# Message passing on one core: add and low part in alternating halves, attr_lo two groups ahead, W1's low part on VectorE

## Chip, core and metric

One core of a Trainium2 chip. The metric is device time in microseconds of one execution; the kernel before takes 548.85 us, the median of three runs (546.45 to 549.13).

## What is computed

One graph layer over 1250 nodes of 512 features and 20000 edges that are sorted by their target. Cut to what matters:

```python
h0 = relu(layernorm(x))
msg = relu(h0[src] + (edge_attr @ W_edge + b_edge))          # 20000 x 512
aggr = segment_sum(msg, dst)
h = (1 + eps) * h0 + aggr
h = gelu(layer_norm(h @ W1 + b1, g1, be1))                    # 512 -> 1024
h = gelu(layer_norm(h @ W2 + b2, g2, be2))                    # 1024 -> 512
h = layer_norm(h0 + h, gA, bA)
out = x + layer_norm(h + gelu(h @ M1) @ M2, gB, bB)
```

## The kernel before

Products are in float32 accuracy by three products of rounded operands: each operand is split into a high part (rounded by ScalarE) and a low part (the difference), and `three` (L1152) adds low x high, high x low and high x high.

**The edge stage**, some 30 to 294 us of the span, walks over 40 groups of four tiles of 128 edges (the last has one tile), two tiles to a pair. For each group:

- SyncE loads edge attributes, two groups at a time (`refill_attr`, L399), into a ring of six groups; a refill waits until the second pair of a group four before has been embedded. The last four transfers of the stage are W1 in four chunks of 512 KB (`load_w1`, L385), all behind the last refill (L405).
- GpSimd gathers the source rows of each tile from a table in HBM by an indirect DMA (L506), 157 in a row; `rows` holds three groups, so that a gather may run up to six pairs ahead of the addition that frees its place (L505). Behind them stand the four subtractions that make W1's low part (L509 to L513).
- ScalarE makes `attr_hi` three groups ahead (`split_attr`, L578), the high part of each message `msg_hi` (`message_high`, L684), and the one-hot matrices that select a window of 128 nodes. After the groups 35 to 38 it also copies one chunk of W1 (`w1_high`, L593).
- PE embeds a pair (`embed`, L1158) into one of three pairs of PSUM banks: two matmul passes in full float32 for the second tile, `three` for the first, which needs `attr_lo`. It then adds the messages to their window by one-hot products (`scatter_last`, L1218). Where a group's edges reach over a second window, `scatter_extra` (L1187) first visits the first window and opens the next; it waits for the low parts of both pairs.
- VectorE adds embedding and gathered rows (`add_rows`, L963: `z`, 128x1024, from PSUM and SBUF) and makes the message's low part (`msg_low`, L971: from `z` and `msg_hi`, both in SBUF), and `attr_lo` (`split_attr`, L880).

Nothing reorders this: each engine works through its instructions in the written order, and waits at semaphores. On VectorE, `group` (L976) writes for group g: add of pair 0, `attr_lo` of group g+1, low part of pair 0 of group g-1, add of pair 1, low part of pair 1 of g-1. On PE, `step` (L1228) writes for group g: embedding of pair 1 of g+1, the scatter of pair 0 of g-1 (ahead of it the second window's part), embedding of pair 0 of g+2, the scatter of pair 1 of g-1. An embedding waits for `attr_lo` of its group and for the add three pairs back, whose banks it takes. An add waits for its gathered rows and its embedding.

At the stage's end VectorE copies the last window out of PSUM (L996); the first node stage begins: PE transposes, ScalarE and VectorE split the transposed tile (`lhs_low`, L1001), and PE multiplies with W1 (`product`, L1281), after all four chunks of W1's low part (L1330).

## Time and profile before

| | us |
|---|---|
| timed runs, median (lowest, highest) | 548.85 (546.45, 549.13) |
| profiled execution, its own time | 551.03 |
| its span, first to last instruction | 549.2 |
| PE busy | 479.2 (87%) |
| VectorE busy | 397.7 (72%) |
| ScalarE busy | 307.9 (56%) |
| GpSimd busy | 309.7 (56%) |
| mean granted TensorE clock | 0.955 |

An engine's busy time is the union of its instructions; on VectorE and ScalarE neighbours overlap by a little, so the distance between two starts tells what one costs in a row. The time ahead of an instruction stands in brackets behind its row with what ended it; "issue" there is a wait for nothing that the profile shows. A TensorE clock of 1.0 is 2.4 GHz and 0.5 is 1.2 GHz.

### The profile page before, as it was taken

How to read it: one execution, taken by the hardware profiler on the slowest of the kernel's cores; microseconds unless marked ns; L12 is line 12 of the kernel's file. 1: busy time of each engine (PE TensorE's matmuls, PEld its weight loads, DVE VectorE, ACT ScalarE, POOL GpSimd, SP SyncE). 2: the span in 40 equal slices, each digit the busy share in tenths (PEclk: the TensorE clock that was granted, in tenths of full speed). 3: DMA queues.
4: the chain of work that ended last, by engine and by line, in shares of the span. 5: the costliest groups of instructions: out<-in, count | busy, mean ns of one | idle time of the engine just before them, and what ended most of it. 6: DMA issues, size and time to landing. Idle time of an engine off the chain costs nothing.

```text
span 549.2 us, 7371 instructions
## 1 busy us (share of the span) xinstructions
PE 479.2 (87%) x1969; PEld 360.3 (66%) x1969; DVE 397.7 (72%) x568; ACT 307.9 (56%) x588; POOL 309.7 (56%) x295
## 2 busy tenths in 40 slices
PE   1266699993999999996978999999999997999994
PEld 0134367662666666674646888888888887888883
DVE  6963799872979898875893577778999844562475
ACT  3483578671888797876672555556665565013000
POOL 4577688785788888888831345434663541330152
PEclk9978799997899999997989999999999997999998
DMA  8667667776777667778503733143541140130122
GB/s 284 237 203 235 187 200 229 228 221 191 205 223 210 207 212 225 207 232 304 149 2 136 249 99 112 76 162 92 168 153 52 46 117 19 38 110 6 38 78 76
DMA packets 31420, 85.39 MB, mean 155 GB/s; under 512 B 4592, under 2 KB 4928, under 8 KB 31360
## 3 DMA queue, kind: packets, MB, share of 16 engines
q0 software_dynamic: 12560, 41.17, 25.6%
q1 hardware_dynamic: 17984, 42.74, 23.0%
q10 hardware_dynamic: 816, 0.77, 0.5%
q8 instruction: 27, 0.44, 0.3%
q14 instruction: 33, 0.27, 0.2%
HBM read 72.07 MB, written 5.24 MB: 141 GB/s over the span
## 4 chain that ended last, share of the span: by engine, by line
PE 58%; issue 11%; DVE 10%; POOL 10%; DMA 7%; ACT 2%; another core or an unknown queue 1%; SPq 0%; POOLq 0%; DVEq 0%; ACTq 0%
PE ps_t L1179 10%; PE ps_u L1154 9%; PE ps_u L1155 9%; PE ps_u L1156 9%; POOL rows L506 8%; PE ps_u L1164 4%; PE ps_t L1155 4%; PE ps_t L1156 4%; PE ps_t L1154 4%; DVE msg_lo L973 3%; DMA rows<-gather_table,src_idx 3%; PE ps_t L1164 3%; PE ps_t L1278 2%; DVE z L968 2%; DMA xin<-in_x 2%
## 5 line engine op out<-in xcount | busy, mean ns | idle before, releaser
L506 POOL DMA_INDIRECT rows<-gather_table,src_idx x157 | 189.1, 1204 | 58.6 <-issue 47.6
L688 ACT ACTIVATE msg_hi<-z 128x1024 fp32r<-128x1024 f32 (+1 forms) x79 | 83.0, 1050 | 63.1 <-DVE z L968 41.7
L973 DVE SCALAR_TENSOR_TENSOR msg_lo<-z,msg_hi 128x1024 fp32r<-128x1024 f32 (+1 forms) x79 | 104.3, 1323 | 0.0
L517 POOL TENSOR_TENSOR var_eps<-mv,eps_t 128x1 f32<-128x1 f32 x40 | 21.4, 536 | 135.4 <-ACT squares L746 70.7
L968 DVE TENSOR_TENSOR z<-ps_u,rows 128x1024 f32<-128x1024 f32 (+1 forms) x53 | 64.2, 1211 | 39.5 <-issue 27.4
L1164 PE MATMUL ps_u<-we_raw,attr_raw 128*128 128x512 f32 x104 | 56.2, 622 | 21.3 <-DVE attr_lo L883 17.0
L1179 PE MATMUL ps_t<-msg_lo,onehot 128*128 128x512 f32 x157 | 66.5, 423 | 0.0
L1154 PE MATMUL ps_u<-w_hi,lhs_lo 128*128 128x512 f32 x160 | 64.6, 404 | 1.1 <-DVE lhs_lo L1009 1.1
L1156 PE MATMUL ps_u<-w_hi,lhs_hi 128*128 128x512 f32 x160 | 63.0, 393 | 0.0
L1155 PE MATMUL ps_u<-w_lo,lhs_hi 128*128 128x512 f32 x160 | 62.8, 393 | 0.0
L1179 PE MATMUL ps_t<-msg_hi,onehot 128*128 128x512 f32 x157 | 62.0, 395 | 0.0
L616 ACT ACTIVATE apart<-iota,neg_rel_last 128x128 f32<-128x128 f32 x160 | 50.5, 387 | 0.0
L1164 PE MATMUL ps_t<-we_raw,attr_raw 128*128 128x512 f32 x52 | 29.8, 657 | 20.4 <-DVE attr_lo L883 15.5
L1154 PE MATMUL ps_u<-we_hi,attr_lo 128*128 128x512 f32 x53 | 43.6, 823 | 0.8 <-DVE attr_lo L883 0.8
L526 POOL TENSOR_TENSOR w_lo<-w_raw,w_hi 128x512 f32 (+1 forms) x24 | 32.6, 1361 | 19.7 <-ACT w_hi L736 15.0
L968 DVE TENSOR_TENSOR z<-ps_t,rows 128x1024 f32<-128x1024 f32 x26 | 31.8, 1221 | 16.2 <-issue 13.3
L1154 PE MATMUL ps_u<-ff_in_hi,w_lo 128*128 128x512 f32 (+1 forms) x96 | 35.9, 374 | 3.7 <-ACT ff_hi L798 3.7
L1164 PEld LDWEIGHTS ps_u<-we_raw,attr_raw 128*128 128x128 f32 x104 | 20.4, 199 | 27.9 <-DVE we_lo L878 17.9
L746 ACT ACTIVATE squares<-work,neg_shift 128x512 f32<-128x512 f32 (+1 forms) x30 | 25.9, 863 | 22.3 <-DVE neg_mean L1034 22.2
L1039 DVE SCALAR_TENSOR_TENSOR work<-ps_u,b 128x1024 f32<-128x1024 f32 (+1 forms) x20 | 19.1, 956 | 25.8 <-PE ps_u L1156 25.3
L797 ACT ACTIVATE ff_full<-ps_u 128x512 f32<-128x512 f32 (+1 forms) x24 | 12.6, 525 | 43.9 <-PE ps_u L1156 38.1
L1102 DVE TENSOR_TENSOR ff_lo<-ff_full,ff_hi 128x512 fp32r<-128x512 f32 (+2 forms) x24 | 17.2, 724 | 26.4 <-ACT ff_hi L798 26.3
(155 smaller groups left out, 1087.9 us busy)
## 6 DMA issues: line engine op xcount, KB each, us to landing
attr_raw<-in_attr_t SPq DMA_DIRECT2D x20, 512.0 KB
w_raw<-in_W SPq DMA_DIRECT2D x24, 256.0 KB, 3.2
tile_in<-mid SPq DMA_DIRECT2D x10, 512.0 KB, 3.8
res<-in_x SPq DMA_DIRECT2D x20, 256.0 KB, 2.7
xin<-in_x SPq DMA_DIRECT2D x5, 512.0 KB, 7.7
gather_table<-tab SPq DMA_DIRECT2D x5, 512.0 KB, 3.0
out<-work SPq DMA_DIRECT2D x10, 256.0 KB, 2.0
rows<-gather_table,src_idx POOLq DMA_INDIRECT x157
```

What stands on the lines that cost most here:

```text
L506: g.indirect_dma_start(rows[:, group.r, e % TPG, :], None, gather_table[:, :], bass.IndirectOffsetOnAxis(src_idx[:, e:e + 1].bitcast(u32), ...
L526: g.tensor_tensor(w_lo[1 - s % 2][:, cols], w_raw[:, p, :], w_hi[1 - s % 2][:, cols].bitcast(f32), ALU.subtract).then_inc(w_lo_done, 1)
L616: last = a.activation(apart[:, e, :], iota[:, 0:P], ACT.Square, bias=neg_rel_last[:, ds(g.gr, 1), e:e + 1].rearrange("p a e -> p (a e)"))
L688: a.activation(pair(msg_hi, g, p), summed(g, p), ACT.Relu).then_inc(msg_hi_done, 1)
L746: a.activation(squares[:, first:first + width], x, ACT.Square, bias=neg_shift[:, slot:slot + 1], scale=float(width) ** -0.5, accum_out=mv[ ...
L968: v.tensor_tensor(summed(g, p), embedded(g, p), rows[:, g.r, 2 * p:2 * p + g.in_pair(p), :].rearrange("p a d -> p (a d)"), ALU.add).then_i ...
L973: v.scalar_tensor_tensor(pair(msg_lo, g, p), summed(g, p), 0.0, pair(msg_hi, g, p).bitcast(f32), ALU.max, ALU.subtract).then_inc(msg_lo_do ...
L1154: t.matmul(o, lhs[1][cols], rhs[0][rcols], start=first, stop=False)
L1155: t.matmul(o, lhs[0][cols], rhs[1][rcols], start=False, stop=False)
L1156: return t.matmul(o, lhs[0][cols], rhs[0][rcols], start=False, stop=last)
L1164: t.matmul(o[:, D:2 * D], attr_raw[:, g.k, (2 * p + 1) * P:(2 * p + 2) * P], we_raw[:, :], start=True, stop=True)
L1179: last = t.matmul(summed_in(bank), selection[:, e, :], m[:, g.r, e * D:(e + 1) * D], start=False, stop=(e == end and m is msg_hi), skip_gr ...
```

## The change

Three things are moved or cut in pieces; no other arithmetic is done.

1. `add_rows` and `msg_low` work on one tile of a pair (128x512) at a time, and VectorE takes an add's half and a low part's half in turns. The waits stand ahead of a pair's first half, and the second half tells the others.
2. `attr_lo` gets a ring of three groups instead of two, and is made two groups ahead, between the halves of pair 0 and pair 1. It waits in addition for the embedding three groups back, whose place it takes.
3. W1's four loads stand singly behind four earlier refills; ScalarE copies the chunks after the groups 33 to 36; the four subtractions move from GpSimd to VectorE: two behind the stage's last low part, one behind the last window's copy, one between the first two `lhs_low`. PE waits for each chunk in its first product instead of for all of them ahead of it.

```diff
-        attr_lo = sb("attr_lo", [P, 2, SPLIT], f32r, edge)
+        attr_lo = sb("attr_lo", [P, RING, SPLIT], f32r, edge)
...
             for m in range(ATTR_PAIRS, NG // 2):
                 refill_attr(m, m % ATTR_PAIRS)
-            for c in range(W1_CHUNKS):
-                load_w1(c)
+                if m >= NG // 2 - W1_CHUNKS - 2 and m < NG // 2 - 2:
+                    load_w1(m - (NG // 2 - W1_CHUNKS - 2))
...
-            for c in range(W1_CHUNKS):
-                cols = slice(c * W1_COLS, (c + 1) * W1_COLS)
-                pool.wait_ge(w_hi_done, c + 1)
-                g.tensor_tensor(w_lo[0][:, cols], w1_raw[:, cols], w_hi[0][:, cols].bitcast(f32),
-                                ALU.subtract).then_inc(w_lo_done, 1)
...
-                c = gr - (NG - 1 - W1_CHUNKS)
+                c = gr - (NG - 3 - W1_CHUNKS)
                 if 0 <= c < W1_CHUNKS:
                     w1_high(c)
...
                 dve.wait_ge(attr_hi_done, g.gr + 1)
-                v.tensor_tensor(by_pair(attr_lo[:, g.q, :]), apart_tiles(attr_raw[:, g.k, :]), by_pair(attr_hi[:, g.r, :].bitcast(f32)),
+                if not zero(g.gr, RING - 1):
+                    dve.wait_ge(emb_done[1], g.gr - RING + 1)
+                v.tensor_tensor(by_pair(attr_lo[:, g.r, :]), apart_tiles(attr_raw[:, g.k, :]), by_pair(attr_hi[:, g.r, :].bitcast(f32)),
...
+            split_attr(fixed(1))
+
+            def half(t, a):
+                return t[:, a * D:(a + 1) * D]
+
+            def add_rows(g, p, a):
+                if a == 0:
+                    dve.wait_ge(rows_in[g.slot(p)], 32 * g.lap + 16 * g.in_pair(p))
+                    dve.wait_ge(emb_done[p], g.gr + 1)
+                    if not zero(g.gr, 1):
+                        dve.wait_ge(msg_lo_done, 2 * g.gr + p + 1 - ZRING)
+                add = v.tensor_tensor(half(summed(g, p), a), half(embedded(g, p), a), rows[:, g.r, 2 * p + a, :], ALU.add)
+                if a == g.in_pair(p) - 1:
+                    add.then_inc(z_done, 1)
+
+            def msg_low(g, p, a):
+                if a == 0:
+                    dve.wait_ge(msg_hi_done, 2 * g.gr + p + 1)
+                low = v.scalar_tensor_tensor(half(pair(msg_lo, g, p), a), half(summed(g, p), a), 0.0,
+                                             half(pair(msg_hi, g, p), a).bitcast(f32), ALU.max, ALU.subtract)
+                if a == g.in_pair(p) - 1:
+                    low.then_inc(msg_lo_done, 1)
 
             def group(g):
-                add_rows(g, 0)
-                if not (isinstance(g.gr, int) and g.gr + 1 >= NG):
-                    split_attr(g.next(1))
-                if not zero(g.gr):
-                    msg_low(g.next(-1), 0)
-                if g.pairs == 2:
-                    add_rows(g, 1)
-                if not zero(g.gr):
-                    msg_low(g.next(-1), 1)
+
+                for p in range(2):
+                    for a in range(2):
+                        if p < g.pairs and a < g.in_pair(p):
+                            add_rows(g, p, a)
+                        if not zero(g.gr):
+                            msg_low(g.next(-1), p, a)
+                    if p == 0 and g.gr + 2 < NG:
+                        split_attr(g.next(2))
...
+            def w1_low(c):
+                cols = slice(c * W1_COLS, (c + 1) * W1_COLS)
+                dve.wait_ge(w_hi_done, c + 1)
+                v.tensor_tensor(w_lo[0][:, cols], w1_raw[:, cols], w_hi[0][:, cols].bitcast(f32),
+                                ALU.subtract).then_inc(w1_lo_done, 1)
+
+            w1_low(0)
+            w1_low(1)
...
             dve.wait_ge(acc_done, 2)
             alone(dve)
+            w1_low(2)
...
-            for p in range(2):
-                lhs_low(0, p, p)
+            lhs_low(0, 0, 0)
+            w1_low(3)
+            lhs_low(0, 1, 1)
...
                     for k in range(KT[s]):
+                        if s == 0 and zero(i) and c == 0:
+                            pe.wait_ge(w1_lo_done, k + 1)
...
-                pe.wait_ge(w_lo_done, W1_CHUNKS + CHUNKS * s)
+                if s:
+                    pe.wait_ge(w_lo_done, CHUNKS * s)
```

VectorE in the middle of the edge stage, one group before (z is the sum of embedding and rows, ps_u1 and ps_t1 are the embedding's banks):

```order
L968 TENSOR_TENSOR z<-ps_u1,rows 128x1024
L883 TENSOR_TENSOR attr_lo<-attr_raw,attr_hi 128x256
L973 SCALAR_TENSOR_TENSOR msg_lo<-z,msg_hi 128x1024
L968 TENSOR_TENSOR z<-ps_t1,rows 128x1024
L973 SCALAR_TENSOR_TENSOR msg_lo<-z,msg_hi 128x1024
```

and now:

```order
L970 TENSOR_TENSOR z<-ps_u1,rows 128x512
L977 SCALAR_TENSOR_TENSOR msg_lo<-z,msg_hi 128x512
L970 TENSOR_TENSOR z<-ps_u1,rows 128x512
L977 SCALAR_TENSOR_TENSOR msg_lo<-z,msg_hi 128x512
L880 TENSOR_TENSOR attr_lo<-attr_raw,attr_hi 128x256
L970 TENSOR_TENSOR z<-ps_t1,rows 128x512
L977 SCALAR_TENSOR_TENSOR msg_lo<-z,msg_hi 128x512
```

Four wide instructions have become eight narrow ones (the last two, the second halves of pair 1, are left out), and attr_lo, now of the group after the next, has moved from behind the first add to behind pair 0's low part.

VectorE at the end of the edge stage, before:

```order
L968 TENSOR_TENSOR z<-ps_u0,rows 128x512
L973 SCALAR_TENSOR_TENSOR msg_lo<-z,msg_hi 128x1024 x2
L973 SCALAR_TENSOR_TENSOR msg_lo<-z,msg_hi 128x512
L290 TENSOR_LOAD plan
L996 REGISTER_ALU
L996 ISA
L996 COPY acc<-ps_t0 128x512
L1009 TENSOR_TENSOR lhs_lo0<-ps_t0,lhs_hi0 128x512
L1009 TENSOR_TENSOR lhs_lo1<-ps_t1,lhs_hi1 128x512
```

and now (w_lo0 is W1's low part):

```order
L970 TENSOR_TENSOR z<-ps_u0,rows 128x512
L977 SCALAR_TENSOR_TENSOR msg_lo<-z,msg_hi 128x512 x5
L1002 TENSOR_TENSOR w_lo0<-w1_raw,w_hi0 128x1024 x2
L290 TENSOR_LOAD plan
L1011 REGISTER_ALU
L1011 ISA
L1011 COPY acc<-ps_t0 128x512
L1002 TENSOR_TENSOR w_lo0<-w1_raw,w_hi0 128x1024
L1025 TENSOR_TENSOR lhs_lo0<-ps_t0,lhs_hi0 128x512
L1002 TENSOR_TENSOR w_lo0<-w1_raw,w_hi0 128x1024
L1025 TENSOR_TENSOR lhs_lo1<-ps_t1,lhs_hi1 128x512
```

Two of W1's subtractions stand ahead of the closing copy, one ahead of the first lhs_lo and one ahead of the second.

SyncE's transfers in the edge stage, before (w_raw stands for the place that W1 is loaded to):

```order
L381 DMA attr_raw<-in_attr_t 128x1024
L394 DMA gather_table<-tab 128x2x512 x5
L381 DMA attr_raw<-in_attr_t 128x1024 x19
L388 DMA w_raw<-in_W 128x1024 x4
L418 DMA tile_in<-acc 128x512
```

and now:

```order
L394 DMA gather_table<-tab 128x2x512 x5
L381 DMA attr_raw<-in_attr_t 128x1024 x14
L388 DMA w_raw<-in_W 128x1024
L381 DMA attr_raw<-in_attr_t 128x1024
L388 DMA w_raw<-in_W 128x1024
L381 DMA attr_raw<-in_attr_t 128x1024
L388 DMA w_raw<-in_W 128x1024
```

The four loads have moved from behind the last refill to behind the 14th to 17th of the 19 behind the table.

## Rows read from the trace of the kernel before

**Rows 1.** Busy us by stretch: length, then PE, PEld, DVE, ACT, POOL, clock, DMA, GB/s.
```profile
42.00:60.00 18.00, 9.86 (x30) 6.05 (x28) 6.54 (x8) 5.22 (x10) 12.07 (x12) 0.89 0.70 214
60.00:123.00 63.00, 60.39 (x209) 40.67 (x210) 57.21 (x58) 49.67 (x100) 50.51 (x42) 0.95 0.71 219
123.00:136.00 13.00, 4.84 (x18) 3.02 (x16) 2.36 (x2) 2.67 (x5) 8.42 (x9) 0.82 0.71 203
136.00:244.00 108.00, 106.38 (x381) 72.98 (x382) 94.41 (x95) 87.53 (x181) 85.93 (x68) 0.97 0.70 209
251.20:255.30 4.10, 0.00 (x0) 0.00 (x0) 3.55 (x4) 1.88 (x3) 3.19 (x4) 0.86 1.04 406
255.40:261.00 5.60, 5.60 (x11) 3.79 (x12) 3.67 (x4) 5.14 (x11) 4.69 (x4) 0.50 0.66 198
...
282.00:285.30 3.30, 0.09 (x1) 0.00 (x0) 3.30 (x4) 3.30 (x7) 2.55 (x1) 0.94 0.02 5
285.40:288.30 2.90, 2.90 (x7) 2.32 (x8) 2.90 (x3) 2.90 (x7) 1.39 (x2) 0.50 0.01 3
```

**Rows 2.** Timeline of VectorE, one group: start, us, instruction, [idle before, what ended it].
```profile
90.47 1.23 DVE L968 TENSOR_TENSOR z<-ps_u,rows 128x1024 f32<-128x1024 f32 x1
91.61 0.42 DVE L883 TENSOR_TENSOR attr_lo<-attr_raw,attr_hi 128x256 fp32r<-128x256 f32 x1
91.94 1.22 DVE L973 SCALAR_TENSOR_TENSOR msg_lo<-z,msg_hi 128x1024 fp32r<-128x1024 f32 x1
...
94.21 1.22 DVE L973 SCALAR_TENSOR_TENSOR msg_lo<-z,msg_hi 128x1024 fp32r<-128x1024 f32 x1
```

**Rows 3.** Timeline of PE: the first matmuls of two embeddings, two pairs apart.
```profile
88.66 1.02 PE L1164 MATMUL ps_u<-we_raw,attr_raw 128*128 128x512 f32 x2
...
93.60 1.02 PE L1164 MATMUL ps_t<-we_raw,attr_raw 128*128 128x512 f32 x2
```

**Rows 4.** Groups by line, GpSimd, 27 to 272: busy us, mean ns, idle before.
```profile
L506 POOL DMA_INDIRECT rows<-gather_table,src_idx x157 | 189.1, 1204 | 58.6 <-issue 47.6 <-DVE z L968 5.9 <-DMA gather_table<-tab 5.1
```

**Rows 5.** Timeline of GpSimd: two gathers.
```profile
93.15 0.94 POOL L506 DMA_INDIRECT rows<-gather_table,src_idx  x1 [0.30 <-issue]
94.40 1.85 POOL L506 DMA_INDIRECT rows<-gather_table,src_idx  x1 [0.30 <-DVE z L968]
```

**Rows 6.** Timeline of VectorE: the two longest waits.
```profile
57.63 1.23 DVE L968 TENSOR_TENSOR z<-ps_t,rows 128x1024 f32<-128x1024 f32 x1 [7.16 <-issue]
...
136.01 1.23 DVE L968 TENSOR_TENSOR z<-ps_u,rows 128x1024 f32<-128x1024 f32 x1 [10.47 <-issue]
```

**Rows 7.** Timeline of PE around them: an embedding's last matmul, two embeddings' first.
```profile
43.74 0.39 PE L1156 MATMUL ps_t<-we_hi,attr_hi 128*128 128x512 f32 x1
...
61.51 1.22 PE L1164 MATMUL ps_t<-we_raw,attr_raw 128*128 128x512 f32 x1 [5.31 <-DVE attr_lo L883]
...
137.62 1.22 PE L1164 MATMUL ps_t<-we_raw,attr_raw 128*128 128x512 f32 x1 [9.78 <-DVE attr_lo L883]
```

**Rows 8.** Timeline of VectorE at the edge stage's end.
```profile
251.28 1.23 DVE L968 TENSOR_TENSOR z<-ps_u,rows 128x1024 f32<-128x1024 f32 x1 [4.54 <-DMA rows<-gather_table,src_idx]
...
270.02 6.41 DVE L973 SCALAR_TENSOR_TENSOR msg_lo<-z,msg_hi 128x1024 fp32r<-128x1024 f32 x1
...
283.48 0.68 DVE L968 TENSOR_TENSOR z<-ps_u,rows 128x512 f32<-128x512 f32 x1
284.08 6.70 DVE L973 SCALAR_TENSOR_TENSOR msg_lo<-z,msg_hi 128x1024 fp32r<-128x1024 f32 x3
294.16 0.69 DVE L996 COPY acc<-ps_t  x1 [3.39 <-PE ps_t L1179]
296.23 1.29 DVE L1009 TENSOR_TENSOR lhs_lo<-ps_t,lhs_hi 128x512 fp32r<-128x512 f32 x2 [1.38 <-ACT lhs_hi L725]
```

**Rows 9.** Timeline of SyncE's queue: the four loads of W1.
```profile
241.68 2.19 SPq L388 DMA_DIRECT2D w_raw<-in_W  x4
```

**Rows 10.** Timeline of GpSimd behind the last gather: two subtractions for W1.
```profile
270.60 4.73 POOL L512 TENSOR_TENSOR w_lo<-w_raw,w_hi 128x1024 fp32r<-128x1024 f32 x2
```

More of the change, by code:

```diff
@@ L961, in _ @@
             dve.wait_ge(rel_ready, 1)
-            def add_rows(g, p):
-                dve.wait_ge(rows_in[g.slot(p)], 32 * g.lap + 16 * g.in_pair(p))
-                dve.wait_ge(emb_done[p], g.gr + 1)
-                if not zero(g.gr, 1):
-                    dve.wait_ge(msg_lo_done, 2 * g.gr + p + 1 - ZRING)
-                v.tensor_tensor(summed(g, p), embedded(g, p),
-                                rows[:, g.r, 2 * p:2 * p + g.in_pair(p), :].rearrange("p a d -> p (a d)"), ALU.add).then_inc(z_done, 1)
@@ L989, in _ @@
             for p in range(fixed(NG - 1).pairs):
-                msg_low(fixed(NG - 1), p)
+                for a in range(fixed(NG - 1).in_pair(p)):
+                    msg_low(fixed(NG - 1), p, a)
+            def w1_low(c):
[5 more added lines that the diff above has]
+            w1_low(1)
             hi = window(plan_words(ENG.DVE, NG, LATE + 2)[0])
@@ L1164, in embed @@
                     t.matmul(o[:, D:2 * D], attr_raw[:, g.k, (2 * p + 1) * P:(2 * p + 2) * P], we_raw[:, :], start=True, stop=True)
-                three(o[:, 0:D], (attr_hi[:, g.r, :], attr_lo[:, g.q, :]), (slice(None), slice(p * P, (p + 1) * P)),
+                three(o[:, 0:D], (attr_hi[:, g.r, :], attr_lo[:, g.r, :]), (slice(None), slice(p * P, (p + 1) * P)),
                       (we_hi, we_lo), (slice(None), slice(0, D)), True, True).then_inc(emb_done[p], 1)
@@ L1340, in _ @@
             turn(2, 2, 0)
-            pe.wait_ge(w_lo_done, W1_CHUNKS + CHUNKS * 2)
+            pe.wait_ge(w_lo_done, CHUNKS * 2)
             pe.wait_ge(lhs_lo_done, 2 * NT + 2)
```

10 lines of the change are left out of this document (3 added, 7 removed).

## The prediction

> **What bounds the kernel now.** Read first the busy times by stretch [rows 1]: in 60:123 PE is busy 60.39 of 63.0 us, in 136:244 106.38 of 108.0. There the edge stage goes at PE's pace. It stands still in four places: 42:60 (9.86 of 18.0 busy), 123:136 (4.84 of 13.0), 251.2:255.3 (0.00) and 282:285.3 (0.09). Read next one group on the two engines that share the pace. On VectorE the add into z begins at 90.47, attr_lo at 91.61 (pitch 1.14, though the add lasts 1.23: neighbours overlap), the first msg_lo 0.33 later [rows 2]. Four of 1.14 and an attr_lo of 0.33 make 4.89 us of work. PE starts an embedding at 88.66 and the one two pairs later at 93.60: 4.94 us [rows 3]. So VectorE has 0.05 us to spare in a plain group. In 136:244, which holds 19 groups, some with a second window, PE needs 106.4 / 19 = 5.60.
>
> GpSimd issues 157 gathers of 1204 ns on average [rows 4]. Undisturbed, one takes 0.94; the one at 94.40 met a msg_lo that had begun at 94.21 [rows 2] and took 1.85: it ended 0.94 after that msg_lo [rows 5]. The Trainium skill says otherwise in one place ("SBUF — State Buffer", § Who interferes with whom: the two-input form takes only the shared read interface, and descriptor generation needs the write interface, marked as inferred). By that the gathers would gain nothing from halves, and the sum would be 1 us higher; the row decides against it.
>
> The two long stalls: the add at 57.63 waited 7.16, that at 136.01 10.47, put down to nothing that the profile shows [rows 6]. For the first, the embedding that it adds to ended at 44.13 by PE's record [rows 7]. I can name no cause. Nothing in the change touches that embedding, so I keep both stalls and price their absence as a rival.
>
> At the end the add at 251.28 waited 4.54 for gathered rows, the msg_lo at 270.02 took 6.41 us instead of 1.22, and three from 284.08 took 6.70 [rows 8]. Beside the first lie the four W1 loads, issued in a row from 241.68 [rows 9]; beside the second GpSimd's two W1 subtractions at 270.60 [rows 10]. After both, PE's granted clock was 0.50, its 1.2 GHz level, for 5.6 and 2.9 us [rows 1].
>
> **The change part by part.** The sum is made against the profiled execution, 551.03 us (span 549.2). The median of the timed runs is 548.85, 2.2 lower; that is taken off at the end.
>
> *W1's loads, spread over four earlier refills.* In the row of four they held the gathers, VectorE and then PE: 4.1 us idle and half of 5.6 at the lower clock, 6.9 together [rows 1]. Each now follows one refill of the same size in a stretch where PE sets the pace and the gathers are up to six pairs ahead, which is what hides it. I take 6.0 of it as won; bounds 0 (each load holds the gathers as the row of four did) and 6.9. SP's queue: a load stands ahead of the next refill, which waits for groups still to come, so SP has time. ScalarE's copies of W1 move two groups earlier, the same count.
>
> *W1's low part from GpSimd to VectorE.* PE's wait in 282:285.3 (3.2) and half of 2.9 at the lower clock, 4.65 in all, follow from the drawn-out msg_lo instructions. With GpSimd idle by then, what is next late is the msg_lo half that the last second window waits for, still the last of its group: I take 3.5 (bounds 1.5 and 4.65). The four subtractions, 1.14 each like the msg_lo of the same width, must be paid on VectorE: two lie in the 3.39 us that it waits before the closing copy at 294.16, the third in the 1.38 before lhs_lo at 296.23 [rows 8], the fourth ahead of the second lhs_lo, while PE is in its first product. Cost 0; with that cover gone 1.14 for the fourth, 4.6 for all.
>
> *attr_lo two groups ahead.* After each long stall PE's next embedding waited for attr_lo, by 5.31 and 9.78 us [rows 7], since attr_lo stands behind the late add. Moved ahead of it, at the first stall what is next late is the add at 57.63, done at 58.86: 61.51 - 58.86 = 2.6. At the second, the sum that this embedding waits for was long done, so PE does it within the stall: between 0 and half a group, 2.5; I take 1.4. Together 4.0 (bounds 0 and 5.1). In the stretches where PE is busy without a break it brings nothing. The new waits: attr_lo for ScalarE's attr_hi of two groups on (a rival below), with the second add behind it on VectorE, GpSimd's row buffers and PE's next embedding behind that; and for an embedding three groups back, long done.
>
> *Halves.* The one row of half width, the add at 283.48, is followed 0.60 later by the next, though it lasts 0.68 [rows 8]: two halves cost 1.20 against 1.14. Four instructions of a group become eight: 4 x 0.06 = 0.24, VectorE's group 4.89 + 0.24 = 5.13, now over PE's 4.94. It is paid where no second window holds PE: some 13 groups x 0.19 = +2.5. Bounds: 0, and 40 x 0.24 = +9.6. The Trainium skill speaks against halves ("VectorE: DVE Perf Modes", § The TRN2 errata): a fixed cost per instruction, 58 cycles in its formula, 60 ns by its 0.96 GHz. By that an estimate of 4 x 0.060 = 0.24 per group, the row's own figure.
>
> What halves give back: a gather waits out at most a half, 0.6 where it was 1.14, and the pattern half add, half msg_lo leaves it a free slot every 1.2 us, about a gather's own pitch (0.94 and 0.3 to the next). That ends the waits for gathered rows in 60:123, where PE lacks 2.6 us in all: -1.0 (bounds 0 and -2.6). In 136:244 it gives nothing.
>
> The sum: -6.0 - 3.5 - 4.0 - 1.0 + 2.5 = -12.0; 551.0 - 12.0 = 539.0 profiled, 537 for the median. With the terms nearer their bounds 530 to 544. All behind the closing copy at 294.16 stays as it is.
>
> **The rivals.**
> *The long stalls go.* They are 18.0 - 9.9 and 13.0 - 4.8, 16.3 us of idle PE. Were they a matter of when engines meet, the new order could lose one or both. For it: nothing in the program needs them. Against: PE's instructions there are the same in the same order. Both gone: 537 - 16.3 + 4.0 (the attr_lo term lies in them) = 525; one: 531; with the restart at the lower clock saved too, down to 518.
>
> *attr_lo's new wait.* attr_hi is the last but the plan's events in ScalarE's group, and ScalarE is busy 49.67 of 63.0 and 87.53 of 108.0 us [rows 1], about 4 us of a plain group. If it comes late, VectorE halts with the second add behind it. Against: the 0.9 us of 4.94 that ScalarE has left. If it failed by 0.25 us in each of 40 groups, +10: 547, no change.
>
> *Slower: halves that don't overlap.* Evidence for the pitch of 0.60 is one row. If an add from PSUM and a msg_lo from SBUF in turns can't begin before the other is done, a half costs its full 0.68: 8 x 0.68 + 0.33 = 5.77 a group. Against PE's 5.60 that is +3.2 over the 19 groups of 136:244, against 4.94 in some 17 plain ones +14.1, so 17.3 in place of 2.5: 537 + 14.8 = 552. It decides from a pitch of 0.67, where the sum is nothing. For it: VectorE has almost no slack. Against: whole instructions of both kinds overlap today by 0.09. The same page and section gives about 150 cycles as the measured fixed term of a lone instruction. By that a half would be an estimate of (150 + 512) / 0.96 = 690 ns, and this rival would hold; the row's duration is near that figure, its pitch is not.
>
> *The loads take back what they gave.* If each W1 load holds the gathers by a quarter of 6.9, the first term is 0: 543.
>
> **How the numbers follow.** The forecast 0.58 (with the loads' rival, inside its own range of 530 to 544); the stalls go 0.20 (518 to 531); attr_lo's wait 0.10 (544 to 550); halves that don't overlap 0.12 (550 to 560). A measurement of this kernel tells about 0.5% from no change, 546.1 to 551.6. Faster 0.58 + 0.20 + 0.02 = 0.80; within 0.09 (most of attr_lo's wait, the edge of the last); slower 0.11. The range leaves out the slower rival and the far end of the vanished stalls: 517 to 549.
>
> **What would show it.** Right: no VectorE instruction over 1.5 us after 265; no gap of PE over 2 us between 240 and the closing copy; halves 0.60 apart; gathers near 1.0 us on average; GpSimd done with them well before its 270.6 of now; the two stalls still there, PE's embedding after each beginning before the next group's first add. Wrong: halves 0.68 apart or VectorE busy without a break; idle time ahead of attr_lo put down to attr_hi; a stall in a new place or none; rows landing late near four refills; PE waiting in its first product for W1.

## The result: 558.6 us, 1.7% slower

The changed kernel takes 558.62 us, the median of ten runs (554.03 to 564.87), against 548.75 for the kernel before beside it (545.01 to 553.58, ten runs). The ratio is 1.0167, its 95% interval 1.0126 to 1.0207. Ratios, here and below, leave out the executions that took over 1.5% more than the fastest of their kernel; medians keep them. The forecast was 537, the range 517 to 549: the sign was wrong and the range missed it by 10 us. The profiled execution takes 560.95 us, its span 559.1; before these were 551.03 and 549.2.

The loss lies in the edge stage. VectorE's closing copy starts at 306.83 instead of 294.16 [rows 8], 12.7 later; behind it 252.3 us are left instead of 255.0 (250.0 to 253.1 in the profiles of all experiments but e9, which has 255.8; e2, whose node stages are those of before, has 252.5, so the 2.8 us are not the change's). Some 10 of the 12.7 are waits of VectorE ahead of z. The view of waits groups them by what ended them: total us, how often, the longest. Before, from 30 to 310:

```profile
DVE z L968 <- issue: 40.8, 13, 10.5
DVE z L968 <- DMA rows<-gather_table,src_idx: 14.4, 11, 4.5
```

and after:

```profile
DVE z L970 <- issue: 61.4, 16, 7.3
DVE z L970 <- DMA rows<-gather_table,src_idx: 3.9, 3, 1.5
```

Waits for rows fell by 10.5 us. Waits for nothing that the profile shows rose by 20.6. VectorE's busy time in the stage is nearly the same, 205.0 and 206.9 us: the halves add 39 x 0.24 = 9.4 and W1 2.4, and the drawn-out instructions of [rows 8] lose 5.2 and 3.7 (the last of the three is of half width).

### The profile page after: what moved, and what is told of

Read it like the earlier page. It is cut to its first block, busy times and chain, and to the rows that moved or that the text cites. A ratio compares the mean times of both kernels' runs of the same rounds, so it can differ in the third digit from the quotient of the medians.

```text
span 559.1 us, 7568 instructions
## 1 busy us (share of the span) xinstructions
PE 479.3 (86%) x1969; PEld 357.4 (64%) x1969; DVE 402.0 (72%) x728; ACT 308.2 (55%) x588; POOL 267.3 (48%) x291
## 4 chain that ended last, share of the span: by engine, by line
PE 59%; DVE 20%; issue 12%; DMA 3%; POOL 2%; ACT 1%; another core or an unknown queue 1%; DVEq 1%; SPq 0%; POOLq 0%; ACTq 0%
PE ps_t L1196 12%; PE ps_u L1171 8%; PE ps_u L1172 8%; PE ps_u L1173 8%; DVE msg_lo L977 6%; PE ps_u L1181 5%; DVE z L970 5%; PE ps_t L1171 4%; PE ps_t L1172 4%; PE ps_t L1173 4%; PE ps_t L1181 2%; DVE work L1040 2%; DMA xin<-in_x 2%; PE ps_t L1190 2%; PE ps_t L1295 1%
## 5 line engine op out<-in xcount | busy, mean ns | idle before, releaser
L506 POOL DMA_INDIRECT rows<-gather_table,src_idx x157 | 158.5, 1009 | 101.7 <-DVE z L970 52.8
L977 DVE SCALAR_TENSOR_TENSOR msg_lo<-z,msg_hi 128x512 fp32r<-128x512 f32 x157 | 107.0, 683 | 0.0
L970 DVE TENSOR_TENSOR z<-ps_u,rows 128x512 f32<-128x512 f32 x105 | 71.8, 686 | 43.1 <-issue 40.4
L1181 PE MATMUL ps_u<-we_raw,attr_raw 128*128 128x512 f32 x104 | 57.2, 633 | 27.6 <-DVE attr_lo L880 16.9
L1172 PE MATMUL ps_u<-w_lo,lhs_hi 128*128 128x512 f32 x160 | 62.8, 393 | 0.0
L1196 PE MATMUL ps_t<-msg_hi,onehot 128*128 128x512 f32 x157 | 62.8, 400 | 0.0
L970 DVE TENSOR_TENSOR z<-ps_t,rows 128x512 f32<-128x512 f32 x52 | 35.6, 686 | 22.2 <-issue 21.0
L1171 PE MATMUL ps_u<-we_hi,attr_lo 128*128 128x512 f32 x53 | 43.8, 826 | 0.0
L1171 PE MATMUL ps_u<-ff_in_hi,w_lo 128*128 128x512 f32 (+1 forms) x96 | 34.5, 360 | 3.7 <-ACT ff_hi L793 3.7
L1196 PEld LDWEIGHTS ps_t<-msg_lo,onehot 128*128 128x128 f32 x157 | 30.8, 196 | 9.6 <-issue 2.9
L1196 PEld LDWEIGHTS ps_t<-msg_hi,onehot 128*128 128x128 f32 x157 | 30.5, 194 | 9.3 <-issue 2.7
```

The costliest lines, as they stand in the source:

```text
L506: g.indirect_dma_start(rows[:, group.r, e % TPG, :], None, gather_table[:, :], bass.IndirectOffsetOnAxis(src_idx[:, e:e + 1].bitcast(u32), ...
L970: add = v.tensor_tensor(half(summed(g, p), a), half(embedded(g, p), a), rows[:, g.r, 2 * p + a, :], ALU.add)
L977: low = v.scalar_tensor_tensor(half(pair(msg_lo, g, p), a), half(summed(g, p), a), 0.0, half(pair(msg_hi, g, p), a).bitcast(f32), ALU.max, ...
L1171: t.matmul(o, lhs[1][cols], rhs[0][rcols], start=first, stop=False)
L1172: t.matmul(o, lhs[0][cols], rhs[1][rcols], start=False, stop=False)
L1181: t.matmul(o[:, D:2 * D], attr_raw[:, g.k, (2 * p + 1) * P:(2 * p + 2) * P], we_raw[:, :], start=True, stop=True)
```

## The profile after

First what came as predicted. VectorE's timeline of a group, answering to [rows 2]; halves start 0.60 apart, and the group that begins at 74.65 would be 5.13 long. Then comes a wait of 4 us:

```profile
76.45 0.68 DVE L977 SCALAR_TENSOR_TENSOR msg_lo<-z,msg_hi 128x512 fp32r<-128x512 f32 x1
77.05 0.69 DVE L970 TENSOR_TENSOR z<-ps_u,rows 128x512 f32<-128x512 f32 x1
77.65 0.69 DVE L977 SCALAR_TENSOR_TENSOR msg_lo<-z,msg_hi 128x512 fp32r<-128x512 f32 x1
78.25 0.69 DVE L970 TENSOR_TENSOR z<-ps_u,rows 128x512 f32<-128x512 f32 x1
78.85 0.69 DVE L977 SCALAR_TENSOR_TENSOR msg_lo<-z,msg_hi 128x512 fp32r<-128x512 f32 x1
79.45 0.42 DVE L880 TENSOR_TENSOR attr_lo<-attr_raw,attr_hi 128x256 fp32r<-128x256 f32 x1
83.86 0.69 DVE L970 TENSOR_TENSOR z<-ps_u,rows 128x512 f32<-128x512 f32 x1 [3.99 <-issue]
```

Others like it on the same timeline, answering to [rows 6]:

```profile
61.63 0.69 DVE L970 TENSOR_TENSOR z<-ps_u,rows 128x512 f32<-128x512 f32 x1 [7.34 <-issue]
...
106.07 0.69 DVE L970 TENSOR_TENSOR z<-ps_t,rows 128x512 f32<-128x512 f32 x1 [4.31 <-issue]
...
128.28 0.69 DVE L970 TENSOR_TENSOR z<-ps_u,rows 128x512 f32<-128x512 f32 x1 [3.98 <-issue]
```

61.63, 83.86, 106.07, 128.28: one every 22.2 us, that is every seven pairs (3.5 x 5.13 + 4.2); behind them the waits come 11.7 to 22.4 us apart. PE's timeline shows what the add at 83.86 waits for: the embedding whose last matmul starts at 77.23. PE itself goes on without a break until it runs out of work at 83.49:

```profile
77.23 0.40 PE L1173 MATMUL ps_u<-we_hi,attr_hi 128*128 128x512 f32 x1
...
83.10 0.39 PE L1196 MATMUL ps_t<-msg_hi,onehot 128*128 128x512 f32 x1
85.90 2.04 PE L1181 MATMUL ps_u<-we_raw,attr_raw 128*128 128x512 f32 x2 [2.42 <-DVE z L970]
```

So the embedding was over at 77.63 by PE's record and VectorE learned of it 6.2 us later. The trace's record of signals says the same: four signals of PE, of instructions that end at 77.63, 80.10, 81.00 and 82.57, all arrive between 83.78 and 84.01. Signals of no other engine lag like that: of VectorE's and ScalarE's between 40 and 285 us the trace recorded 216 of 381, none of them over 0.1 us behind an end of their instructions; of the 91 of PE, 40 were.

Not all of the sixteen waits for nothing shown are of this kind. At 140.00 the embedding itself was late, behind the matmuls of a second window, and its signal came at once. PE's timeline, then VectorE's:

```profile
132.47 0.79 PE L1196 MATMUL ps_t<-msg_lo,onehot_first 128*128 128x512 f32 x1 [6.12 <-issue]
...
139.50 0.40 PE L1173 MATMUL ps_u<-we_hi,attr_hi 128*128 128x512 f32 x1
```

```profile
140.00 0.69 DVE L970 TENSOR_TENSOR z<-ps_u,rows 128x512 f32<-128x512 f32 x1 [4.09 <-issue]
```

The waits at 173.67, 228.05, 260.13 and 292.23 are like it. Set each wait against the end of the embedding that its add needs: of the 61.4 us, 41.0 lie behind that end and are late signals; before, it was 23.5 of 40.8. So what grew are the late signals, and the two long waits of before were the rarer form of something that now recurs. What GpSimd does around 83.86, on its timeline:

```profile
79.61 1.08 POOL L506 DMA_INDIRECT rows<-gather_table,src_idx  x1 [0.30 <-issue]
80.99 0.94 POOL L506 DMA_INDIRECT rows<-gather_table,src_idx  x1 [0.30 <-issue]
86.02 1.15 POOL L506 DMA_INDIRECT rows<-gather_table,src_idx  x1 [4.09 <-DVE z L970]
```

Fourteen gathers stand between the pause that ends at 63.80 and this one, at a pitch of 1.25 to 1.5 us. GpSimd stops at 81.93, since no row buffer comes free while VectorE waits, and 1.85 us later PE's signals are there; at the eight stalls with late signals from 83 to 280 us the first of these comes 1.1 to 2.1 us behind the last gather, and each of the eight follows 12 or 14 gathers behind GpSimd's last pause of over 2 us. The gathers, answering to [rows 4]:

```profile
L506 POOL DMA_INDIRECT rows<-gather_table,src_idx x157 | 158.5, 1009 | 101.7 <-DVE z L970 52.8 <-issue 44.1 <-DMA gather_table<-tab 4.8
```

1009 ns instead of 1204. A group's four gathers take 4 x (1.01 + 0.30) = 5.2 us, about VectorE's own 5.13; before they took 6.0. GpSimd now waits for VectorE (52.8 us), where before it was mostly behind.

The end of the stage, answering to [rows 8] and [rows 10]:

```profile
300.72 2.36 DVE L1002 TENSOR_TENSOR w_lo<-w_raw,w_hi 128x1024 fp32r<-128x1024 f32 x2
306.83 0.69 DVE L1011 COPY acc<-ps_t  x1 [3.75 <-PE ps_t L1196]
307.66 1.23 DVE L1002 TENSOR_TENSOR w_lo<-w_raw,w_hi 128x1024 fp32r<-128x1024 f32 x1
308.90 0.69 DVE L1025 TENSOR_TENSOR lhs_lo<-ps_t,lhs_hi 128x512 fp32r<-128x512 f32 x1
309.51 1.22 DVE L1002 TENSOR_TENSOR w_lo<-w_raw,w_hi 128x1024 fp32r<-128x1024 f32 x1
```

W1's subtractions cost nothing: VectorE still waits 3.75 us ahead of the copy, and lhs_lo starts 2.07 behind it, as before.

## The experiments

Theory H at the start was only "the halves bring it". It became **theory L**: GpSimd's issuing of gathers without a break holds PE's signals back, and the time in which a VectorE instruction with both inputs in SBUF holds a gather is a break. The times, and the waits on VectorE ahead of z in one profiled execution each (total us, count). The last column is the part of the waits for nothing shown, of those over 0.5 us, that lies over 0.1 us behind the end of the add's embedding by PE's record: signals that came late. The rest lies ahead of that end, where PE itself was late.

| kernel | us | ratio to before, 95% | for nothing shown | for rows | late signals |
|---|---|---|---|---|---|
| before | 548.75 | 1 | 40.8 (13) | 14.4 (11) | 23.5 |
| changed | 558.62 | 1.017 (1.013 to 1.021) | 61.4 (16) | 3.9 (3) | 41.0 |
| e1 halves alone | 563.83 | 1.027 (1.017 to 1.038) | 62.8 (23) | 3.4 (3) | 42.7 |
| e2 attr_lo alone | 552.0 | 1.001 (0.995 to 1.007) | 46.2 (19) | 15.1 (15) | 24.9 |
| e3 W1 alone | 541.95 | 0.988 (0.974 to 1.002) | 43.8 (11) | 11.9 (11) | 26.8 |
| e4 without halves | 548.69 | 1.001 (0.996 to 1.005) | 54.6 (17) | 7.9 (7) | 34.3 |
| e17 halves and W1 | 560.35 | 1.021 (1.013 to 1.029) | 60.5 (24) | 3.4 (3) | 42.7 |
| e5 no gathers | 516.96 | 0.948 (0.937 to 0.958) | none | 5.2 (4) | none |
| e6 half rows | 557.17 | 1.021 (1.010 to 1.033) | 56.5 (15) | none | 40.3 |
| e7 changed, long pauses | 563.33 | 1.027 (1.015 to 1.039) | 20.0 (11) | 47.6 (28) | 9.3 |
| e8 W1 alone, long pauses | 579.56 | 1.065 (1.054 to 1.076) | 1.0 (2) | 84.7 (48) | 0.8 |
| e9 one small break a group | 561.86 | 1.021 (1.012 to 1.029) | 63.5 (17) | 4.4 (4) | 47.1 |
| e10 two small breaks a group | 539.57 | 0.984 (0.975 to 0.993) | 14.9 (9) | 23.1 (18) | 1.1 |
| e11 adds in halves alone | 545.96 | 0.995 (0.991 to 1.000) | 51.1 (12) | 5.1 (4) | 28.3 |
| e12 low parts in halves alone | 544.39 | 0.995 (0.992 to 0.999) | 49.5 (13) | 5.6 (4) | 28.0 |
| e13 three pairs ahead | 546.11 | 1.000 (0.995 to 1.006) | 29.8 (15) | 14.6 (12) | 20.5 |
| e14 four pairs ahead | 556.53 | 1.017 (1.011 to 1.022) | 55.3 (15) | 3.2 (3) | 37.7 |
| e15 W1 alone, three ahead | 540.38 | 0.983 (0.976 to 0.989) | 27.3 (14) | 27.6 (26) | 11.4 |
| e16 three ahead, one break | 549.9 | 1.002 (0.997 to 1.007) | 35.6 (21) | 9.6 (10) | 20.3 |
| e18 gathers cut loose | 693.48 | 1.276 (1.259 to 1.293) | 177.4 (9) | 5.4 (4) | 177.3 |

(The profiled executions took 540.65 us for e13, 543.43 for e16, 536.26 for e10, 555.25 for e2 and 569.22 for e9. Waits put down to "remote", which is as empty, are counted in: 2.5 us in e13, 3.0 in e14, 3.4 in e16, 107.6 in e18. Ratios go by the runs of before made with each kernel, whose medians were 543.3 to 550.3.)

### Which part of the change

Each of the three parts alone, on the kernel before, and then pairs of parts. e1 takes from the change's diff the new `add_rows`, `msg_low` and `group`, with attr_lo one group ahead as before, though behind pair 0's low part. Of this diff and those below only the lines that matter are shown:

```diff
...
+                    if p == 0 and g.gr + 1 < NG:
+                        split_attr(g.next(1))
```

> The kernel before with the halves alone; attr_lo stays one group ahead and W1 as before. Theory H (the halves bring the loss: VectorE's group of 5.13 us passes PE's 4.94 and the waits of about 4 us for nothing the profile shows, some 15 of them in the changed kernel, come with it): 558 to 566 us, such waits every four to five groups, and the four W1 loads and GpSimd's subtractions still cost their 9.5 us. Rival A (attr_lo two groups ahead lets PE run further ahead of VectorE, and the waits come from that): 549 to 553 us, no more long waits than before. Rival W (the spread W1 loads hold gathers or PE): same as rival A, 549 to 553.

e2 takes the ring of three and the new place of attr_lo:

```diff
...
                 add_rows(g, 0)
-                if not (isinstance(g.gr, int) and g.gr + 1 >= NG):
-                    split_attr(g.next(1))
                 if not zero(g.gr):
                     msg_low(g.next(-1), 0)
+                if g.gr + 2 < NG:
+                    split_attr(g.next(2))
```

> The kernel before with attr_lo two groups ahead alone, whole pairs, W1 as before. Theory H: 543 to 549 us, the two long waits of before and few others. Rival A: 555 to 565 us, with waits of about 4 us on VectorE every four to five groups. Rival W: 543 to 549.

e3 takes W1's part:

```diff
-            for c in range(W1_CHUNKS):
-                load_w1(c)
+                if m >= NG // 2 - W1_CHUNKS - 2 and m < NG // 2 - 2:
+                    load_w1(m - (NG // 2 - W1_CHUNKS - 2))
...
```

with the subtractions on VectorE.

> The kernel before with W1's part alone (loads spread, subtractions on VectorE); whole pairs, attr_lo one group ahead. Theory H and rival A: 538 to 544 us, no VectorE instruction over 1.5 us and no wait over 4 us for gathered rows near the end. Rival W: 549 us or more, rows landing late near the four spread loads.

e4 is e2 and e3 together, that is the changed kernel with whole pairs.

> The changed kernel with whole pairs again (attr_lo two groups ahead and W1's part stay). Theory H: 533 to 542 us, at most the two long waits of before. Rival A: 550 to 560 us, waits of about 4 us all along. Rival W: 545 to 552.

e17, run later, is e1 and e3 together: the changed kernel with attr_lo as before.

> The changed kernel with attr_lo one group ahead as before (halves and W1's part stay). If attr_lo two groups ahead costs what it cost on whole pairs (548.7 against 542.0 with W1's part alone): 549 to 554 us. If it costs nothing beside the halves, which bring the long waits anyway: 556 to 561. If it gains its 4 us at the long waits as predicted: 561 to 565.

Measured: e1 563.83, e2 552.0, e3 541.95, e4 548.69, e17 560.35. Rival W falls: W1's part alone does not lose; it gains some 7 us, though its interval reaches just over 1. Theory H holds for the bulk: halves cost 14.5 us alone and 18.4 beside W1's part. Rival A may be half right: attr_lo two groups ahead costs nothing alone, but the medians differ by 6.7 beside W1's part, with 34.3 us of late signals instead of 26.8. The scatter of e3, 539.08 to 548.98 in four executions, leaves that open. Beside the halves it is worth 1.7, about the middle case of e17.

### Is it the gathers, and their bytes?

e5 gathers for three groups alone, whose rows all later groups add; e6 gathers half rows, with as many instructions and descriptors:

```diff
-            for e in range(TILES):
+            for e in range(RING * TPG):
...
```

> The changed kernel with gathers for the first three groups alone; all later groups add the rows that these left (145 of 157 gathers are left out, so the sums are of other rows; every other instruction stays). Theory G (PE's signals reach VectorE late when gather transfers run without a pause for some 10 us, and come through when they stop): no wait of VectorE over 1.5 us for nothing the profile shows behind the fourth group, the edge stage at 5.1 to 5.7 us a group, 500 to 520 us in all. Rival P (the late signals come from the pace of PE and VectorE themselves, GpSimd and the transfers have nothing to do with it): waits of about 4 us every four to five groups as in the changed kernel, 540 to 558.

```diff
-                g.indirect_dma_start(rows[:, group.r, e % TPG, :], None, gather_table[:, :],
+                g.indirect_dma_start(rows[:, group.r, e % TPG, 0:D // 2], None, gather_table[:, :].rearrange("n (h d) -> (n h) d", h=2),
```

> The changed kernel with gathers of half a row (256 of 512 columns, the other half stays zero and the rows are others, so the sums are wrong in both halves); 157 gathers of 128 descriptors as before, half the bytes. Theory G, if the bytes in transfer are what counts: as without gathers, 500 to 525 us. Theory G', if GpSimd's issuing counts and not the bytes: the 4 us waits stay, 545 to 560. Rival P: the same as G', 545 to 560.

Without gathers the same PE and VectorE programs take 516.96 us, and no add waits for nothing shown. The waits of e5 all have a name:

```profile
DVE z L969 <- PE ps_u L1172: 13.8, 6, 3.7
```

Rival P, that PE and VectorE do it between themselves, falls. With half the bytes all stays: 557.17 us, and the gathers still take 1012 ns:

```profile
L509 POOL DMA_INDIRECT rows<-gather_table,src_idx x157 | 158.9, 1012 | 91.6 <-DVE z L973 47.3
```

So it is the gathers, not the bytes that they move. Whether it is GpSimd's issuing or the descriptors, of which e6 has as many as the changed kernel, these two runs don't tell apart.

### Pauses

e7 (on the changed kernel) and e8 (on e3) make GpSimd wait ahead of each eighth gather until the one before has landed:

```diff
+                if e and e % 8 == 0:
+                    last = fixed((e - 1) // TPG)
+                    pool.wait_ge(rows_in[last.slot(1)], 32 * last.lap + 16 * last.in_pair(1))
```

> The changed kernel in which GpSimd, before every eighth gather (each second group), waits until the gather before has landed: a pause of some 2 us in the transfers, so eight gathers take 8 x 1.25 + 2.2 = 12.2 us, 6.1 a group. Theory G: the 4 us waits for nothing the profile shows go, short waits for rows take their place, the edge stage at 5.6 to 6.2 a group instead of 6.6: 527 to 547 us. Rival P: the 4 us waits stay and the pauses come on top: 560 to 575.

> The kernel before with W1's part alone and the same pauses of GpSimd each second group. Theory G: the long waits go, 522 to 538 us against 542 without pauses. Rival P: 542 to 552.

Both came out slower, e8 by far: in time theory G fails, and e7's 563.33 lies in rival P's range. In the trace G's mechanism holds: the late signals fall from 41.0 us to 9.3 and from 26.8 to 0.8. What was wrong is the price. GpSimd's timeline of e7 shows a pause of 4.40 where I had put 2.2:

```profile
65.07 0.95 POOL L509 DMA_INDIRECT rows<-gather_table,src_idx  x1 [0.30 <-issue]
70.42 0.94 POOL L509 DMA_INDIRECT rows<-gather_table,src_idx  x1 [4.40 <-DMA rows<-gather_table,src_idx]
```

Eight gathers then take 8 x 0.95 + 7 x 0.30 + 4.4 = 14.1 us, 7.05 a group, and VectorE waits for rows instead (47.6 and 84.7 us).

### Small breaks

e9 puts one small GpSimd instruction ahead of each fourth gather, e10 two:

```diff
+                if e and e % 4 == 0:
+                    for k in range(2):
+                        g.tensor_tensor(spacer[:, k:k + 1], eps_t[:, 0:1], minus_half[:, 0:1], ALU.add).then_inc(spaced, 1)
+                        pool.wait_ge(spaced, 2 * (e // 4 - 1) + k + 1)
```

> The changed kernel with one small GpSimd instruction (128x1, some 0.54 us and its issue) ahead of every fourth gather; nothing else. Theory L (after 13 or 14 gathers at the free pitch of 1.25 us PE's signals stop reaching VectorE until GpSimd has paused; a wide VectorE instruction with both inputs in SBUF, which holds a gather, is such a pause, and the halves took these pauses away): a break of some 0.8 us in each group lets the signals through, the 4 us waits become rare or go, a group's gathers take 5.8 us: 528 to 545 us. Rival M (what counts is how far the gathers are ahead or how many are in flight, not whether GpSimd pauses): waits as before, 555 to 565.

> The same with two small instructions ahead of every fourth gather, some 1.6 us of break and 6.6 us for a group's gathers. Theory L: no 4 us wait is left, VectorE waits for rows instead, 540 to 555 us. Rival M: 4 us waits stay, 560 to 570.

e9 missed theory L's range and lies in rival M's: the breaks were 0.5 to 0.75 us, and the waits recur as before. e10 took 539.57 us, 1.6% less than the kernel before, by breaks of 0.76 to 1.3 us ahead of the same gathers; of its 14.9 us of waits 1.1 are late signals. GpSimd's timeline of e10; two such instructions take only 0.48 to 0.63 together, and the gather behind them meets VectorE's instructions at another time and is held longer:

```profile
66.24 0.95 POOL L512 DMA_INDIRECT rows<-gather_table,src_idx  x1 [0.30 <-issue]
67.20 0.48 POOL L510 TENSOR_TENSOR spacer<-eps_t,minus_half 128x1 f32<-128x1 f32 x2
67.94 1.41 POOL L512 DMA_INDIRECT rows<-gather_table,src_idx  x1 [0.27 <-issue]
...
73.34 0.63 POOL L510 TENSOR_TENSOR spacer<-eps_t,minus_half 128x1 f32<-128x1 f32 x2
74.24 0.96 POOL L512 DMA_INDIRECT rows<-gather_table,src_idx  x1 [0.27 <-POOL spacer L510]
```

```profile
DVE z L976 <- issue: 14.9, 9, 3.7
DVE z L976 <- DMA rows<-gather_table,src_idx: 23.1, 18, 2.7
```

A group's gathers now take 5.5 to 7.0 us, 6.0 in the middle. That is slower than VectorE needs, and yet the kernel gains 19 us on the changed one.

### Halves of one kind

e11 halves the adds alone, e12 the low parts alone (the other kind over whole pairs):

```diff
-                low = v.scalar_tensor_tensor(half(pair(msg_lo, g, p), a), half(summed(g, p), a), 0.0,
...
+                    v.scalar_tensor_tensor(pair(msg_lo, g, p), summed(g, p), 0.0, pair(msg_hi, g, p).bitcast(f32),
...
```

> The changed kernel with msg_lo over whole pairs again, the add still in halves (both halves, then the msg_lo). Theory L: the whole msg_lo holds gathers for up to 1.9 us as without halves, few 4 us waits: 543 to 552 us. Rival V (VectorE's count of instructions, or its group of over 5 us, brings the waits): 553 to 560, waits every four to five groups.

```diff
-                add = v.tensor_tensor(half(summed(g, p), a), half(embedded(g, p), a), rows[:, g.r, 2 * p + a, :], ALU.add)
...
+                    v.tensor_tensor(summed(g, p), embedded(g, p),
...
```

> The changed kernel with the add over whole pairs again, msg_lo still in halves. Theory L: a gather is held by a half msg_lo for at most 1.2 us, so the waits stay as in the changed kernel: 553 to 562 us. Rival V: as with halved adds alone, since VectorE has as many instructions: equal to that run within 3 us.

e11 came as theory L has it, 545.96. e12 did not: 544.39 where L said 553 to 562, by "at most 1.2 us" for a held gather. On its timelines the halves of a low part follow each other, and gathers begin at their start; one is held for 1.42:

```profile
73.09 1.28 DVE L976 SCALAR_TENSOR_TENSOR msg_lo<-z,msg_hi 128x512 fp32r<-128x512 f32 x2
```

```profile
73.16 1.42 POOL L506 DMA_INDIRECT rows<-gather_table,src_idx  x1 [0.30 <-issue]
74.89 0.94 POOL L506 DMA_INDIRECT rows<-gather_table,src_idx  x1 [0.30 <-issue]
```

Half a low part lasts 0.68, so a gather that begins with it could take up to 0.68 + 0.94 (the longest took 1.42); in the changed kernel most begin at other moments. The mean gather is 1075 ns in e12 and 1119 in e11, a group's four take 5.5 and 5.7 us, against 5.2 in the changed kernel. VectorE needs 5.0 a group in e12 and 5.13 in the changed kernel. So the lead that GpSimd loses in each group is 0.5 us against 0.1, and the late signals fall by 13 us in both, as much as the times do (12.7 and 14.2). That a slower GpSimd is what helps fits; that the width of the low part decides, as I had put it, does not. Nor does VectorE's count of instructions decide by itself (rival V): 314 adds and low parts in the changed kernel, 236 in e11 and in e12, 158 in e4, which at 548.69 is slower than both. In e4 the gathers are slower still (1180 ns) and the late signals are 34.3 us, so the pace is not all either.

### How far ahead

e13, e14 and e15 move one number, how many pairs a gather may run ahead of the add:

```diff
-                if e % 2 == 0 and e // 2 >= 2 * RING:
-                    pool.wait_ge(z_done, e // 2 - 2 * RING + 1)
+                if e % 2 == 0 and e // 2 >= 3:
+                    pool.wait_ge(z_done, e // 2 - 3 + 1)
```

> The changed kernel with gathers allowed three pairs ahead of the addition instead of six (the wait alone is moved; GpSimd's pace and all else stay). Theory M (the waits come from GpSimd being far ahead): no 4 us waits, 525 to 545 us. Theory L (they come from GpSimd issuing without a break): the same waits every seven pairs, 555 to 565. Theory E (each wait is the echo of the last one, that travels round the ring of gathered rows): waits every four pairs, some 14 us apart, 570 to 590.

> The same with four pairs ahead. Theory M: fewer and shorter 4 us waits than with six, 535 to 555 us. Theory L: unchanged, 555 to 565. Theory E: waits every five pairs, some 17 us apart, 565 to 580.

> The kernel before with W1's part alone and gathers allowed three pairs ahead instead of six. Theory L (pauses of GpSimd let PE's signals through): whole-width msg_lo instructions hold a gather in nearly every group anyway, so the limit acts at the start alone, where twelve gathers ran freely ahead of two waits of 8.1 and 5.0 us: 530 to 541 us. Theory M (being far ahead is what counts): the waits in the middle go too, 520 to 532. Rival: rows come too late with three pairs, VectorE waits for them, 545 to 560.

e16 is e13 with the single small instruction of e9.

> The changed kernel with three pairs ahead and one small GpSimd instruction ahead of every fourth gather. Theory L: the two kinds of pause add up, waits for nothing the profile shows stay under 2 us: 532 to 543 us. Theory M: as with three pairs alone or slower by the small instructions, 545 to 556.

Theory E, the echo round the ring, falls: with four pairs ahead the first waits still come 22.3 us apart (72.59, 94.92, 117.29 on VectorE's timeline). Theory M does not fit e14, 556.53 as L has it, but e13 is against L: 546.11, and the late signals fall to 20.5 us. With three pairs GpSimd pauses for VectorE by 0.9 to 1.8 us every six to ten gathers, often with no stall of VectorE beside it, which L would count as breaks; I had not seen that coming, so it is a reading and no test; the shorter lead itself is not ruled out. e16 should have added both kinds of pause and did not: 549.9, in theory M's range, with the late signals of e13 (20.3 us).

e15 takes 540.38 us, ratio 0.983 (0.976 to 0.989): with e10 one of the two versions whose interval lies well below both kernels. Against e3 (541.95) the difference is within the runs' scatter, and the waits say why: what no longer waits for nothing waits for rows.

```profile
DVE z L963 <- DMA rows<-gather_table,src_idx: 27.6, 26, 2.8
DVE z L963 <- issue: 27.3, 14, 4.5
```

### GpSimd cut loose

In all of these GpSimd stops whenever VectorE does, so cause and effect go round. e18 cuts that: gathers behind the twelfth go to spare places, and wait only for the landing of the fourth before; the adds use the rows of the first three groups throughout.

```diff
...
+                else:
+                    n = e - RING * TPG
+                    place, landed = spare[:, n % SPARES, :], spare_in[n % SPARES]
+                    if n >= SPARES:
+                        pool.wait_ge(landed, 16 * (n // SPARES))
...
```

> The changed kernel in which the gathers behind the first three groups go to four spare places instead of the rows, each waits only for the landing of the fourth before it, and VectorE adds the rows of the first three groups throughout (the sums are of other rows; 157 gathers are issued as before). So GpSimd issues without a break from about 27 us to 27 + 157 x 1.25 = 223 us and nothing holds it but VectorE's instructions. Theory L (GpSimd's issuing by itself holds PE's signals until it pauses): waits of VectorE of 4 us and more up to about 223 us, none behind it, 540 to 580 in all. Rival C (the signals are late only where GpSimd waits for VectorE's additions): no such waits, 512 to 524 as without gathers.

693.48 us. Rival C falls, and the waits are of 20 to 23 us where L had said 4 and more, and 540 to 580 in all. VectorE's timeline of e18:

```profile
75.42 0.69 DVE L979 TENSOR_TENSOR z<-ps_u,rows 128x512 f32<-128x512 f32 x1 [20.48 <-issue]
...
100.62 0.69 DVE L979 TENSOR_TENSOR z<-ps_u,rows 128x512 f32<-128x512 f32 x1 [22.38 <-remote]
...
125.85 0.69 DVE L979 TENSOR_TENSOR z<-ps_t,rows 128x512 f32<-128x512 f32 x1 [22.74 <-remote]
```

One pair in 25.2 us, the time of twenty gathers. PE had ended the embeddings long before. That for the add at 151.05 has its last matmul at 80.16, on PE's timeline, and was over 70 us ahead of the add on VectorE's:

```profile
80.16 0.63 PE L1184 MATMUL ps_u<-we_hi,attr_hi 128*128 128x512 f32 x1
```

```profile
151.05 0.69 DVE L979 TENSOR_TENSOR z<-ps_u,rows 128x512 f32<-128x512 f32 x1 [22.38 <-issue]
```

The stretches of e18 while GpSimd issues and after it has done (columns as in [rows 1]):

```profile
60.00:240.00 180.00, 32.30 (x63) 18.59 (x63) 18.89 (x32) 14.54 (x29) 125.06 (x133) 0.57 0.69 201
248.00:440.00 192.00, 186.17 (x673) 126.89 (x673) 172.28 (x298) 157.29 (x322) 0.00 (x0) 0.99 0.17 52
```

The same PE program is busy for 18% of the first and 97% of the second. GpSimd's last gather and VectorE's last long wait:

```profile
226.34 0.94 POOL L514 DMA_INDIRECT spare<-gather_table,src_idx  x1 [0.30 <-issue]
```

```profile
246.94 0.69 DVE L979 TENSOR_TENSOR z<-ps_u,rows 128x512 f32<-128x512 f32 x1 [17.47 <-remote]
```

Here the release did not come 2 us behind the last gather but 20, and for most of that time the gathers' transfers were over too: the share of the DMA engines is 0.18 in 229:231 and 0.00 in 231:244. It looks as if something had piled up that takes as long to clear; what it is, no view shows.

**What is shown and what stays open.** Shown: the halves bring the loss (e1, e17); GpSimd's gathers make PE's signals to VectorE late (e5, e18); the bytes don't matter (e6); where gathers come more slowly or with pauses the late signals shrink (e7, e8, e10 to e13, e15). Not settled: whether the issuing or the descriptors count, how long a break must be (e9 had breaks and did not gain), why e4 with its slow gathers still has 34.3 us of late signals, why they come behind 12 or 14 gathers, on what path signals and gathers meet, and whether the recording of the trace, which lacks 165 of the 381 signals of VectorE and ScalarE, has a part in it. Nor do PE's rows by themselves tell late work from late signals: the Trainium skill ("Perfetto Trace Analysis", § Tensor Engine Instruction (MATMUL, LD_WEIGHTS)) says that a matmul's end is computed by the profiler and not seen, and that the signal goes out when PSUM has acknowledged the write. The four signals within 0.23 us speak for late signals, since 4.9 us lie between the ends of their instructions, and PE's later matmuls start without a gap in the meantime.

## Why the prediction was wrong

By its own steps:

- **W1's loads and low part** (-6.0 and -3.5): right in kind. e3 measured -6.7 of 551 by its ratio, -14 to +1 by the interval, against -9.5; beside the halves, e17 against e1, it was -3.5. What was to show it did: no VectorE instruction over 1.5 us behind 265 (those of 3.09 and 2.36 count several), nothing late near the four loads, the subtractions hidden. One sign failed with the stalls: GpSimd's last gather ended at 283.05 and not ahead of 270.6.
- **attr_lo two groups ahead** (-4.0): the step fell. PE's waits for attr_lo from 30 us on fell from 15.5 us to 2.3; in their place it waits for the adds (12.3 us, 2.42 of them at 85.90), which are late by the same signal. I took what is next late from a timeline in which the stall itself stayed where it was. Measured: 0 alone (interval -2.7 to +4.1), +6.7 beside W1's part but not clear of e3's scatter, -1.7 beside the halves.
- **Halves, their pitch** (+2.5): right. 0.60 apart, 5.13 a group; the figure from one row of half width held, and with it the Trainium skill's fixed cost of 58 cycles for a source in SBUF ("VectorE: DVE Perf Modes", § The TRN2 errata), not its 150 for a lone instruction. The 120 cycles that the Trainium skill has there for a source in PSUM, an estimate of (120 + 512) / 0.96 = 658 ns for an add, did not show: adds and low parts both start 0.60 apart. The slower rival, pitch 0.67, fell; that its 552 lies nearer to the result than my 537 is chance.
- **Halves, what they give back** (-1.0): the gathers did as said, 1009 ns instead of 1204, which also bears out the row against the Trainium skill's inference that I weighed ("SBUF — State Buffer", § Who interferes with whom). **This is the step that failed.** It priced a held gather as a loss and nothing else. The runs show that holding also slows GpSimd, and that a GpSimd that isn't slowed makes PE's signals late: 41.0 us of late signals in the changed kernel against 23.5 before, none without gathers (e5). The halves' whole account was to be +1.5; e1 against before makes it +14.5, e17 against e3 +18.4.
- **The two long stalls**: "Nothing in the change touches that embedding, so I keep both." This sentence made the failed step possible. A wait of 7 and 10 us without a cause was in the rows (with two shorter ones of the kind, 4.30 at 47.78 and 1.53 at 123.18), its rival priced only one way (they go), and the change altered the pace of the one engine that runs ahead of all others. Eleven waits for late signals were not among the cases. There was a hint in the trace of before: ahead of both stalls of before the gathers were hardly held. Of the first twelve none took over 1.2 us, of the eighteen ahead of the stall from 125.5 on two took over 1.5. In 136:244, where 16 of 68 were held to 1.85 or longer, no wait for nothing shown was over 2.7, and these ended 0.1 us behind their embeddings.
- **attr_lo's new wait on attr_hi**: 0.3 us in all; it fell.

## To carry to other kernels

A long wait that no view explains is a part of the forecast that can grow as well as vanish: before pricing a change of another engine's pace, look at what every engine does in the microseconds ahead of that wait and ahead of none like it. A hold between two engines can be what paces the one that would run free; when an edit removes it, ask what the freed engine does to third parties. And when gathers from GpSimd can run ahead, the fastest issue is not the best one: here two small instructions between them, which made a group's gathers 0.7 us longer, beat both kernels (e10).
